# A recommendation tower: nine instead of eight embedding tables looked up by matmul, half of the results placed straight from PSUM

### What is the reference?

```python
# r_bottom_output (2048, 128); ids (2048, 26); 26 tables of 1000 to 125000 rows x 128
e = jnp.stack([tbl_0[ids[:, 0]], ..., tbl_25[ids[:, 25]]], axis=1)        # (2048, 26, 128)
all_emb = jnp.concatenate([r_bottom_output[:, None, :], e], axis=1)       # (2048, 27, 128)
gram = jnp.einsum('bfd,bgd->bfg', all_emb, all_emb)
z = gram[:, triu_i, triu_j]                                               # 351 pairs of a sample
h = jnp.concatenate([z, r_bottom_output], axis=1)                         # (2048, 479)
h = jnp.maximum(h @ W_top1 + b_top1, 0.0)                                 # 512
h = jnp.maximum(h @ W_top2 + b_top2, 0.0)                                 # 256
y = h @ W_top3                                                            # (2048, 1)
```

### Which lines change?

Feature 2 joins the looked-up features: nine lookups (five in the first phase, four in the second) and 17 gathers a tile. Of the second phase's four lookups, the first pair's half goes from PSUM to `embT` directly and only the second pair's half is staged. The ids of a tile stand in one of four slots, so the first four tiles are gathered from one early load and a later tile's ids are copied in two pairs ahead. A gather waits for the turn of its own group of the tile two before, not for the whole tile. The ids of the lookups have three slots instead of four, and ScalarE issues their loads after staging a result, where SyncE issued them before. Six tables load at first; tables 7 to 9 load into the places of the first three when those have been split. The core of the diff:

```diff
-LOOKED_UP = (8, 12, 17, 19, 20, 22, 24, 26)
+SETS = ((2, 12, 22, 19, 20), (8, 17, 26, 24))
+LOOKED_UP = SETS[0] + SETS[1]
...
+SLOTS = 4
+WIDE_SLOTS = 3
...
-        staged = sb("staged", [P, NL, WIDE])
+        staged = [sb("staged0", [P, len(SETS[0]), WIDE]), sb("staged1", [P, len(SETS[1]), PAIR])]
...
         def small(n):
-            if n < SMALL_SLOTS:
-                return in_gram[:, n]
-            a = NL - STAGED_ROWS * (NL - n)
-            return staged[0:VROWS, a:a + STAGED_ROWS, :].rearrange("p n (c d) -> p (n c) d", d=P)
+            return in_gram[:, n % SMALL_SLOTS]
...
# SyncE
-            for n in range(SET):
-                load_wide(0, n, True)
-                load_small(sp, len(FIRST_BY_ACT) + n)
+            for n in range(WIDE_SLOTS):
+                load_wide(sp, 0, n)
+                load_small(sp, SMALL_BY_ACT + n)
+            for n in range(SMALL_BY_ACT + WIDE_SLOTS, SMALL_SLOTS):
+                load_small(sp, n)
...
-            for n in range(SET, NL):
-                load_wide(0, n, True)
+            for n in range(SMALL_SLOTS, NL):
+                sp.wait_ge(low_cast, n - SMALL_SLOTS + 1)
+                load_small(sp, n)
...
# GpSimd
-            def gather(i, p, first):
-                if not first:
-                    pool.wait_ge(group_turned, NG * (2 * i + p - 1))
-                    pool.wait_ge(ids_staged, 2 * i + p - 1)
-                else:
-                    pool.wait_ge(first_ids_loaded[p], 16)
-                pool.sem_inc(tile_begun, 1)
+            def gather(i, p, slot, first=False):
+                if first:
+                    pool.wait_ge(first_ids_loaded, 16)
                 for g, features in enumerate(GROUPS):
+                    if not first:
+                        pool.wait_ge(group_turned, NG * (2 * i + p - 2) + g + 1)
+                    pool.sem_inc(group_begun, 1)
...
             for p in range(2):
-                gather(0, p, True)
-            with pool.Fori(1, NPAIR_TILES) as i:
-                for p in range(2):
-                    gather(i, p, False)
+                gather(0, p, p, True)
+            for p in range(2):
+                gather(1, p, 2 + p)
+            with pool.Fori(1, NPAIR_TILES // 2) as d:
+                for e in range(2):
+                    for p in range(2):
+                        i = 2 * d + e
+                        pool.wait_ge(ids_staged, 2 * i + p - SLOTS + 1)
+                        pool.sem_inc(group_begun, 1)
+                        gather(i, p, 2 * e + p)
...
# VectorE, turn_of_pair
-                stage_ids(2 * i + 1, 1)
+                if stage:
+                    for p in range(2):
+                        stage_ids(2 * i + 2 + p, 2 * (1 - b) + p)
...
# ScalarE, stage_lookup
-                act.copy(staged[:, n, :], looked_ps[n % 2][:]).then_inc(looked_staged, 1)
+                if k == 0:
+                    act.copy(staged[0][:, n, :], looked_ps[n % 2][:]).then_inc(looked_staged, 1)
+                else:
+                    place = act.copy(embT[:, :, LOOKED_UP[n]], looked_ps[n % 2][:, 0:PAIR])
+                    if n == NL - 1:
+                        place.then_inc(lookup_placed, 1)
+                    act.copy(staged[1][:, n - FIRST[1], :], looked_ps[n % 2][:, PAIR:WIDE]).then_inc(looked_staged, 1)
+                if load is not None:
+                    load_wide(act, load, (n + WIDE_SLOTS) % NL)
```

More of the change, by code:

```diff
@@ L37 @@
 NL = len(LOOKED_UP)
-SET = NL // 2
-assert NL % 4 == 0
+FIRST = [0, len(SETS[0]), NL]
+SET_OF = [0] * len(SETS[0]) + [1] * len(SETS[1])
 PLACES = []
 for k in range(2):
-    n, copies = SET * k, []
-    for run in evenly_spaced(LOOKED_UP[SET * k:SET * (k + 1)], SET):
+    n, copies = 0, []
+    for run in evenly_spaced(SETS[k], NL):
         copies.append((n, run))
@@ L47 @@
     PLACES.append(copies)
-NPLACES = sum(len(copies) for copies in PLACES)
+NPLACES = 2
 QUAD = 32
@@ L54 @@
 WIDE = 2 * PAIR
+SLOTS = 4
+WIDE_SLOTS = 3
+assert NL % WIDE_SLOTS == 0
 RUNS = 3
@@ L91, in tower @@
     SMALL_SLOTS = F * PAIR // (VCHUNKS * P)
-    STAGED_ROWS = VCHUNKS * P // WIDE
-    assert VCHUNKS % 2 == 0 and STAGED_ROWS * WIDE == VCHUNKS * P
-    assert NL - STAGED_ROWS * (NL - SMALL_SLOTS) > 1
+    assert VCHUNKS % 2 == 0
     PACKED = 16 * len(TRIPLES)
@@ L105, in tower @@
         ids_all = sb("ids_all", [P, TILES, NUM_TABLES], I32)
-        ids_now = [sb(f"ids_now{p}", [P, NUM_TABLES], I32) for p in range(2)]
+        ids_now = sb("ids_now", [P, SLOTS, NUM_TABLES], I32)
         rows = [sb(f"rows{p}", [P, len(GATHERED), P]) for p in range(2)]
@@ L110, in tower @@
         row_number = sb("row_number", [P, VCHUNKS])
-        ids_wide = sb("ids_wide", [P, SET, RUNS, RUN + 1], I32)
+        ids_wide = sb("ids_wide", [P, WIDE_SLOTS, RUNS, RUN + 1], I32)
         onehot = [sb(f"onehot{b}", [P, HALF_CHUNKS, WIDE + 1], F32R) for b in range(2)]
         parts = sb("parts", [P, NL, PARTS, VCHUNKS, P], F32R)
-        staged = sb("staged", [P, NL, WIDE])
+        staged = [sb("staged0", [P, len(SETS[0]), WIDE]), sb("staged1", [P, len(SETS[1]), PAIR])]
         bottom = [sb(f"bottom{b}", [P, PAIR]) for b in range(2)]
@@ L151, in tower @@
         identity_ready = sem("identity_ready")
-        first_ids_loaded = [sem(f"first_ids_loaded{t}") for t in range(2)]
+        first_ids_loaded = sem("first_ids_loaded")
         ids_staged = sem("ids_staged")
-        tile_begun = sem("tile_begun")
+        group_begun = sem("group_begun")
         gathered = [[sem(f"gathered{p}_{g}") for g in range(NG)] for p in range(2)]
@@ L158, in tower @@
         bottom_placed = sem("bottom_placed")
-        wide_loaded = [sem(f"wide_loaded{k}") for k in range(SET)]
+        wide_loaded = [sem(f"wide_loaded{k}") for k in range(WIDE_SLOTS)]
         numbers_made = sem("numbers_made")
@@ L185, in tower @@
         LAST = NPAIR_TILES - 1
-        FIRST_BY_ACT = range(2)
-        LATER_BY_ACT = range(2 + SET, NL)
+        SMALL_BY_ACT = 2
         AHEAD = 2
         def halves_of(k):
-            return [(n, half) for n in range(SET * k, SET * (k + 1)) for half in range(2)]
+            return [(n, half) for n in range(FIRST[k], FIRST[k + 1]) for half in range(2)]
         def first_turns(n):
-            p, slot = n // SET, n % SET
-            return [(p, g) for g in range(NG) if 1 + g * (SET - 1) // NG == slot]
+            return [(p, g) for p in range(2) for g in range(NG) if (1, NL - 4)[p] + g // 2 == n]
         block = ctx.enter_context(nc.Block())
@@ L225, in pack_last, with load_wide @@
                                  ).then_inc(last_packed[queue], 16)
+        def load_wide(engine, q, n):
+            engine.dma_start(ids_wide[:, n % WIDE_SLOTS, :, 0:RUN],
+                             ids_looked[0:1, bass.ds(RUNS * RUN * (NL * q + n), RUNS * RUN)]
+                             .to_broadcast([P, RUNS * RUN]).rearrange("p (r c) -> p r c", r=RUNS)
+                             ).then_inc(wide_loaded[n % WIDE_SLOTS], 16)
         def load_small(engine, n):
@@ L231, in _ @@
         def _(sp):
[L233 to L240, removed]
             def load_bottom(i, b):
                 sp.dma_start(bottom[b][:], bottomT[:, bass.ds(PAIR * i, PAIR)]).then_inc(bottom_loaded, 16)
[L245 to L249, removed]
-            for n in range(SET):
-                load_wide(0, n, True)
-                load_small(sp, len(FIRST_BY_ACT) + n)
+            sp.dma_start(ids_now[:], ids[0:SLOTS * P, :].rearrange("(t p) f -> p t f", p=P)
+                         ).then_inc(first_ids_loaded, 16)
+            for n in range(WIDE_SLOTS):
[3 more added lines that the diff above has]
+                load_small(sp, n)
             sp.dma_start(ids_all[:], ids.rearrange("(t p) f -> p t f", p=P)).then_inc(ids_loaded, 16)
@@ L266, in _ @@
             sp.dma_start(w1[:, CHUNKS, :], W1[NPAIRS:NPAIRS + P, :]).then_inc(weights_loaded, 16)
-            for n in range(SET):
-                load_wide(1, n)
             def pack(j, moved, at=0, width=PAIR, b=None, first=False):
@@ L289, in _ @@
                     pack(j, 2 * j + 2, b=k)
-                    for n in range(SET * k, SET * (k + 1)):
-                        load_wide(q, n)
             for j in range(LAST - 2, LAST):
@@ L320, in gather @@
                             rows[p][:, GATHERED.index(f), :], None, tables[f - 1],
-                            bass.IndirectOffsetOnAxis(ap=ids_now[p][:, f - 1:f], axis=0),
+                            bass.IndirectOffsetOnAxis(ap=ids_now[:, slot, f - 1:f], axis=0),
                         ).then_inc(gathered[p][g], 16)
             for p in range(2):
-                gather(0, p, True)
-            with pool.Fori(1, NPAIR_TILES) as i:
-                for p in range(2):
-                    gather(i, p, False)
+                gather(0, p, p, True)
[8 more added lines that the diff above has]
+                        gather(i, p, 2 * e + p)
             pack_last(pool, "pool")
@@ L338, in look_up @@
```

(63 more changed lines are left out.)

### What did one profiled run look like?

How to read it: one execution, slowest core, us unless ns; L and a number is a source line. 1 busy time by engine, 2 the same in 40 slices (tenths; PEclk the granted TensorE clock), 3 DMA queues, 4 the chain that set the end, 5 groups by cost and what they waited for, 6 DMA issues and landing times.

```text
span 414.6 us, 12536 instructions
## 1 busy us (share of the span) xinstructions
PE 329.6 (80%) x5364; PEld 258.3 (62%) x5364; DVE 231.3 (56%) x375; ACT 152.8 (37%) x264; POOL 280.4 (68%) x299
## 2 busy tenths in 40 slices
PE   0328777679799978978899979688899879857987
PEld 0216545557587756766687657476687658636876
DVE  1638999708917891379637861639547861230220
ACT  2113322456042615425152525134153425351433
POOL 5777767776077777777777777777677777777110
PEclk9977999869999999989999999979999999976989
DMA  6455754522322253223522262223522322232110
GB/s 148 164 176 173 192 145 126 125 59 62 105 73 65 64 151 90 63 61 87 155 57 69 70 174 60 67 54 95 145 57 64 75 74 54 67 85 65 35 23 3
DMA packets 30487, 38.08 MB, mean 92 GB/s; under 512 B 8954, under 2 KB 23457, under 8 KB 30436
## 3 DMA queue, kind: packets, MB, share of 16 engines
q0 software_dynamic: 9312, 18.94, 17.8%
q1 hardware_dynamic: 19626, 15.77, 14.3%
q10 hardware_dynamic: 1498, 2.58, 1.8%
HBM read 34.17 MB, written 0.01 MB: 82 GB/s over the span
## 4 chain that ended last, share of the span: by engine, by line
PE 56%; DVE 24%; issue 8%; DMA 6%; ACT 4%; SPq 1%; DVEq 0%; ACTq 0%
DVE onehot L463 19%; PE looked_ps L342 15%; PE gram_ps L368 14%; PE mlp_ps L400 13%; PE mlp_ps L412 7%; DMA ids_wide<-ids_looked 6%; PE turned L354 6%; ACT embT L544 3%; DVE embT L216 3%; DVE parts L481 2%; PE mlp_ps L420 2%; ACT staged L537 1%; ACT gram L206 0%; SPq L228 0%; ACT embT L216 0%
## 5 line engine op out<-in xcount | busy, mean ns | idle before, releaser
L319 POOL DMA_INDIRECT rows<-tbl,ids_now x288 | 276.5, 960 | 106.7 <-issue 89.6
L463 DVE TENSOR_SCALAR onehot<-ids_wide,row_number 128x513 fp32r<-128x513 int32 x256 | 172.7, 740 | 53.4 <-PE looked_ps L342 34.9
L342 PE MATMUL looked_ps<-onehot,parts 125*128 125x512 f32 x512 | 145.9, 432 | 52.4 <-DVE parts L481 31.5
L342 PEld LDWEIGHTS looked_ps<-onehot,parts 125*128 125x128 f32 x512 | 99.2, 204 | 85.8 <-DVE onehot L463 29.9
L216 DVE COPY embT<-turned 128x512 f32<-128x512 f32 (+2 forms) x84 | 49.0, 590 | 106.0 <-PE turned L354 105.8
L206 ACT COPY gram<-gram_ps 27x432 f32<-27x432 f32 x124 | 63.4, 511 | 72.8 <-PE gram_ps L368 71.7
L368 PE MATMUL gram_ps<-embT 128*27 128x27 f32 x4096 | 58.0, 199 | 27.6 <-issue 17.0
L368 PEld LDWEIGHTS gram_ps<-embT 128*27 128x27 f32 x4096 | 48.4, 110 | 42.9 <-issue 36.7
L537 ACT COPY staged<-looked_ps 128x512 f32<-128x512 f32 x32 | 18.6, 587 | 98.1 <-PE looked_ps L342 82.4
L400 PE MATMUL mlp_ps<-z,w 126*128 126x256 f32 (+1 forms) x216 | 50.5, 372 | 0.4 <-ACT y L593 0.4
L354 PE MATMUL turned<-identity,rows 128*128 128x128 f32 x288 | 47.9, 280 | 2.4 <-issue 1.8
(11 more groups left out here) (20 smaller groups left out, 45.3 us busy)
## 6 DMA issues: line engine op xcount, KB each, us to landing
ids_wide<-ids_looked SPq DMA_DIRECT2D x32, 256.5 KB, 4.7
rows<-tbl,ids_now POOLq DMA_INDIRECT x288, 2.6
gram<-tbl SPq DMA_DIRECT2D x4, 500.0 KB
bottom<-bottomT SPq DMA_DIRECT2D x8, 128.0 KB, 2.4
gram<-tbl ACTq DMA_DIRECT2D x2, 500.0 KB
staged<-tbl ACTq DMA_DIRECT2D x2, 500.0 KB
z<-gram SPq DMA_DIRECT2D x7, 78.0 KB
w<-W ACTq DMA_DIRECT2D x1, 512.0 KB
```

The costliest lines, as they stand in the source:

```text
L319: pool.indirect_dma_start(rows[p][:, GATHERED.index(f), :], None, tables[f - 1], bass.IndirectOffsetOnAxis(ap=ids_now[p][:, f - 1:f], axis=0),
L342: mm = pe.matmul(looked_ps[n % 2][:], parts[0:VROWS, n, part, HALF_CHUNKS * half + c, :], onehot[half][0:VROWS, c, 0:WIDE], start=(half == ...
L463: ins = dve.tensor_scalar(onehot[half][:, c, :], ids_wide[:, n % SET, :, 0:RUN], row_number[:, k:k + 1], None, ALU.is_equal)
```

### How fast was the old version?

| | us |
|---|---|
| median of 3 runs (lowest, highest) | 415.74 (415.45, 417.08) |
| the profiled execution: time, span | 416.37, 414.6 |
| TensorE matmul busy | 329.6 (80%) |
| VectorE busy | 231.3 (56%) |
| ScalarE busy | 152.8 (37%) |
| GpSimd busy | 280.4 (68%) |
| mean granted TensorE clock | 0.938 |

### Did it help?

Run time went up by 6.1%.

The changed kernel took 439.91 us (median of 4 runs, 436.96 to 441.13), the kernel before 415.71 us: the ratio is 1.061, with a 95% interval of 1.056 to 1.066. It is slower by 24.2 us. The profiled execution took 441.13 us, with a span of 439.3 us (before: 416.37 and 414.6).

What follows compares the result with a forecast made beforehand. VectorE was taken to limit the lookup stretch, gathers nearly but not quite the limit. Net +4.3 us in each of three steps, +2 us opening, 1 to 2 us returned: +13 us, 429 us (417 to 439, 8 chances in 10).

Steps and rivals of the forecast that it cites:

- The gathers are nearly, but not quite, the limit; taking 16 away buys slack.: GpSimd, per wide step: 16 fewer gathers free about 20 us of its time, most of which buys slack only.
- the forecast's way to the other side, 402 us: Gathers set the step through buffers: 20 us less, less the 6.6 us longer opening, near 402 us; faster 0.14.
- Two half builds on VectorE in each of three steps, 5.4 us each step, 16.2 us.: First phase of each wide step: ninth lookup adds 2 x 2.71 = 5.4 us on VectorE, no placement between to hide behind.
- Three id slots, reloaded after a lookup is staged, "may add a small wait".: Lookup ids, with three slots and reloaded after staging: may add a small wait; no size given.
- The opening, +2 us.: Opening: ninth table costs 6.6 us of VectorE, against part of its 7.67 us wait for ids; estimate +2 us.
- Direct placement returns 1.05 us a step.: Placing half the results from PSUM removes the 1.99 us copy that the Gram waits 1.05 us for.
- the forecast's 13 us: Whole kernel: net +4.3 us in each of three steps, +13 us; the sum with the other terms is also +13 us.

### Why was the prediction wrong?

It forecast 429 us (417 to 439) and the kernel took 439.9 us: the direction was right, the size was not, 13 us forecast and 24.2 us measured.

The main cause of the slowdown is the ninth lookup with the three id slots that come with it. With the lookup taken out again, feature 2 gathered as before and the rest of the change kept, the kernel took 407.4 us instead of 439.9. The loss stands in the first phases of the three later wide steps, each counted from its first lookup to the start of the MLP: they sum to 76.2 us before, 99.2 us after and 75.1 us with the ninth lookup taken out. These 24.1 us, and 7.0 us up to the start of the first of these phases, are most of the 38.7 us between the spans of the two traces. (The medians differ by 32.5 us; the two profiled executions took 441.13 and 402.43 us.)

Point by point:

- *The gathers are nearly, but not quite, the limit; taking 16 away buys slack.* Right. The trace of before shows no wait of TensorE for gathered rows; in the changed kernel GpSimd waits 44.9 us for transposes to free its rows, 1.2 us before. In the kernel with eight lookups and the rest of the change, no gap between two gathers was longer than 0.3 us, and yet leaving feature 2 out altogether (16 gathers less, 20 us of issue) took the time only from 407.4 to 404.2 us. That speaks against the forecast's way to the other side, 402 us by gathers that set the step; the kernel before was not itself run with fewer gathers. The Trainium skill's page "Perfetto Trace Analysis", section "What "DMA-bound" means", lists an issuing engine's track that is solid with DMA slices as one of three things on which a DMA-bound kernel is bound. Read as a sign that the kernel is bound there, it misleads here: GpSimd's track was solid, and 3.2 us hung on 16 gathers.
- *Two half builds on VectorE in each of three steps, 5.4 us each step, 16.2 us.* Right in size: with the ids loaded early, the first phases were 16.5 us longer with nine lookups than with eight. Right also that VectorE sets the pace, but with little room: with three quarters of the ninth lookup's compares left out, 11.5 us of VectorE's work, the phases became only 6.9 us shorter, because TensorE then ran its matmuls back to back.
- *Three id slots, reloaded after a lookup is staged, "may add a small wait".* This is the step that failed: the term was named, and put at nothing in the sum. ScalarE places 4.35 us of results before it stages, the load of the fourth lookup's ids stands behind that, and VectorE waits 2.48, 2.00 and 1.78 us for it; behind each wait TensorE's clock fell for some microseconds. Loading these ids from SyncE as soon as their slot was free brought the three first phases down by 7.65 us and the kernel from 439.9 to 430.2 us. The trace of before showed how little margin there was, though not the wait. There the first lookup of a first phase was staged at 191.38 us, behind 3.75 us of ScalarE's placements, a load of ids took 4.7 us to land (median), and VectorE began the fourth lookup's one-hot at 196.73 us: by these rows a load issued at that staging would have landed 0.6 us ahead. In the changed kernel the load was issued 4.8 to 5.1 us before VectorE was ready, and took 6.5 to 7.5 us to land. Why the loads landed later was not tested; the DMA engines were 0.78 busy at 199 to 204 us, behind two loads issued 0.7 us apart. The three lines of the kernel before, from its timeline:

```profile
187.51 3.75 ACT L544 COPY embT<-staged 128x512 f32<-128x512 f32 x3
191.38 0.59 ACT L537 COPY staged<-looked_ps 128x512 f32<-128x512 f32 x1
196.73 2.70 DVE L463 TENSOR_SCALAR onehot<-ids_wide,row_number 128x513 fp32r<-128x513 int32 x4
```

- *The opening, +2 us.* Wrong sign. The ninth table does cost its 7.8 us there (69.81 to 77.58 us to the first Gram, eight tables against nine, all else as changed), against 6.6 us forecast, but the rest of the change had saved 11.0 us: VectorE's wait of 7.67 us for the second ids is gone, all of it and not a part, and TensorE's wait for the last placement before the first Gram fell from 3.02 to 0.85 us. Against the kernel before, the first Gram came 3.3 us earlier, and the Grams that follow took 3.1 us longer, so that 0.2 us were left.
- *Direct placement returns 1.05 us a step.* Right in kind, and smaller: the MLP stretches after the second phases of the two looped steps shrank from 18.1 to 17.3 and from 18.2 to 17.7 us, and the Gram no longer waits for the copy.
- *Not in the forecast:* the end. From the end of the last full MLP, 25.4 us remain instead of 21.7. The chain of work there ("issue" is time in which nothing that the profile shows is waited for), before:

```profile
392.92 1.89 PE gram_ps L368 x110
394.81 1.98 issue
396.80 0.96 PE gram_ps L368 x65
397.75 5.40 PE mlp_ps L400 x32
```

and after:

```profile
413.88 1.45 PE gram_ps L360 x81
415.33 2.32 issue
417.65 1.25 PE gram_ps L360 x79
418.89 2.45 issue
421.59 6.30 PE mlp_ps L392 x32
```

Two gaps of "issue" instead of one stand in the same Grams, and the matmuls behind them are slower. All three kernels with nine lookups have two such gaps (24.9 us from that point to the end with the ids loaded early), both with eight have one (21.8 us with 18 gathers a tile). What makes the second gap was not tested.

Added up over the two spans: -0.2 us up to the first of the first phases (-3.3 to the first Gram, +3.1 in the Grams behind it), +23.1 in the first phases, +0.3 in the second, -2.2 in the MLP stretches and +3.7 at the end make 24.7 us. With the ids loaded early the kernel took 12.8 us more than the kernel before beside it, which is the forecast's 13 us; that is partly luck, since the opening that was counted at +2 us and the end that was not counted happen to make up for each other.

### What carries over to other kernels?

An engine that works without a pause may still be off the path: ask whether its consumer waits for it, and look for how long its results lie before they are used. When two or three engines are balanced, moving work off one puts it on another that had as little room; here 20 us of GpSimd's time were bought with 16.5 us in the steps and 7.8 us up to the first Gram, both on the path, and with the waits for ids. And when a buffer loses a slot, price the reload chain (what the issuing engine does first, plus the time to land) against the moment when the next user is ready. A margin near zero, as it was here, is not a small wait: loads that took some 2 us longer than before's median, with the low clock behind each wait, were worth up to 9.8 us.

### What did the runs show of the hardware?

TensorE's stream of single-sample Grams has gaps in which nothing that the profile shows is waited for: 3.9 to 4.8 us at the first Grams of all five kernels with the new opening (1.26 us before), 3.5 to 4.0 us at the head of the loop's second iteration in every kernel (3.95 us before, 3.48 after), 1 to 2.6 us in later ones. Together TensorE waited so before its Grams for 17.0 us before and for 25.8 us after, and these 8.8 us are not explained. The Trainium skill's page "Runtime: NRT & Kernel Launch", section "Instruction fetch mechanics", says that an engine's instructions are refilled in blocks of 256 and that a taken branch whose target is not in the current window of two blocks stops the engine for a fetch, while crossing a block in straight code is mostly hidden. The gap at the loop's head agrees with that; no run here shows that the gaps inside straight Grams are fetches.

In the changed kernel's last first phase the granted TensorE clock fell twice, each time after TensorE had stood still. After the gap at 278.5 us it was at 0.50 of full speed, its lower level of 1.2 GHz, from 285.7 to 289.8 us, and the half lookup of eight matmuls there took 3.78 us instead of 2.1; then it returned to 2.4 GHz. It fell again, to 0.56 on average from 308 to 315 us, after TensorE had been busy for 2.60 of 6.00 us, waiting for the late ids. With the ids loaded early the second fall did not come.
